# A gated cross-attention and feed-forward stack: another order on ScalarE, VectorE and GpSimd in the second attention's loop, and small row transfers issued by ScalarE

## The chip, the cores and the metric

The kernel runs on one core of a Trainium2 chip. The metric is the device time of one execution in microseconds (us). Each engine of the core (PE or TensorE, DVE or VectorE, ACT or ScalarE, POOL or GpSimd, SP or SyncE) works through its own list of instructions in order, and a semaphore wait in that list holds everything behind it on that engine.

## The reference, cut to what matters

```python
x = x + tanh(g_xattn[0]) * L0_attention(layernorm(x), ctx)   # 16 heads of 8, rotary, 256 queries and keys
x = x + tanh(g_ffn[0])   * L0_ffn(layernorm(x))              # 8-bit activations, ternary weights, 256 -> 1024 -> 256
x = x + tanh(g_xattn[1]) * L1_attention(layernorm(x), ctx)   # 16 heads of 128, 4 key/value heads, RMS norms of q and k
x = x + tanh(g_ffn[1])   * L1_experts(layernorm(x))          # 32 experts, best 6 of a softmax router, shared expert

# L1_attention, per batch of 128 tokens:
q = rms_norm((x @ Wq).reshape(S, 16, 128)); k = rms_norm((ctx @ Wk).reshape(S, 4, 128)); v = ctx @ Wv
probs = softmax(q @ k.T / sqrt(128)); out = (probs @ v).reshape(S, 2048) @ Wo
```

There are 16 batches of 128 tokens with 256 channels, all in float32 but for the pieces that are exact in bfloat16.

## The kernel before

Three blocks follow one another. The **first attention** (`layer0_attention`) takes the batches through a software pipeline: in one step, batch i+3 is projected, i+1 is scored for its row maxima, i is scored again with the maxima as three extra rows of the stacked operand and then exponentiated, and i-1 is mixed and merged. A step has 16 sub-steps `v`. The maxima go this way: DVE reduces scores (L492), POOL cuts the maxima into three bfloat16 parts (L692 to L698), PE turns them (L340, at v = 2), ACT copies them out (`rows_out`, L619, at v = 3), and POOL issues two transfers (`place_top`, L703) that put them into rows 48 to 50 and 112 to 114 of `q_stack`. PE waits for both transfers at v = 7, ahead of the first product of the second scoring.

The **middle block** (`middle_layers`) is a pipeline too, one batch per step, 17 steps. In step i four things run side by side on all engines:

- the second attention's projections of batch i+1 (called `first`): keys and values, then four groups of queries `g` = 0 to 3 of four heads. For each of the five projections ACT squares it (L1503), DVE sums (`power_of`, L1364), POOL takes the inverse root (`inverse_rms`, L1573 and L1575), DVE scales (`norm`, L1368), PE turns it (L1236) and ACT copies it out (L1509 for keys, L1512 for queries). The value projection is copied out by ACT (L1536) and frees the PSUM bank that PE's first query projection writes
- the second attention's scores and mixing of batch i (`second`): scores on PE (L1247), maxima (`top`, L1375), exponents on ACT (L1519, four instructions a group), the division (`invert` and `weigh`, L1382 and L1387), turn (L1261), copy (L1394), mixing (L1267), copy (L1556), output projection (L1277)
- the feed-forward of batches i+4 (`quant`), i+3 (`up`) and i+2 (`down`): the input is rounded by ACT (`round_x`, L895) and POOL (`whole_x`, L925); the hidden layer comes in four pieces of 256, each by PE (`gate_up`, L821), ACT (`curve_of`, L906) and DVE (`multiply` L855, `hide` L862), and the next piece's products wait for the `hide` of the one before, since all share one PSUM bank; the hidden layer is rounded by ACT (`round_hidden`, L910) and by POOL in two halves (`whole_hidden`, L931)
- the router of batch i-1 (`third`), and for batch i-2 (`fourth`) the six indirect transfers that send its rows to the experts (L1071), two at a time on POOL in g = 1, 2 and 3, from step 2 on.

The last block runs the experts. The order on each engine is the order in which `step` writes it; nothing reorders it.

## Time and profile before

| | us |
|---|---|
| median of 3 runs | 1354.0 (1351.18 to 1354.6) |
| the profiled execution, its own time | 1348.11 |
| its span, first to last instruction | 1346.2 |
| PE busy | 1218.7 (91%) |
| DVE, ACT, POOL busy | 824.9 (61%), 634.9 (47%), 623.6 (46%) |
| PE's granted clock, mean | 0.990 |

The first attention ends at about 325 us, the middle block lies between 335 and 935 us, and the experts take the rest. A busy time here is a union of an engine's instructions; what an engine loses shows as the idle time before an instruction, with the engine that ended it.

### The profile page before, as it was taken

Reading aid. Unit: us, or ns where it says so; the run is one execution under the profiler, and the core shown is the slowest. Engines: PE = TensorE matmul, PEld = TensorE weight load, DVE = VectorE, ACT = ScalarE, POOL = GpSimd, SP = SyncE. Lnnn points to the kernel's source line nnn. Section 1 sums busy time; section 2 is a strip of 40 time slices with the busy share of each in tenths; the row PEclk is TensorE's granted clock in tenths of the full one; section 3 lists DMA queues with packets and bytes.
Section 4 is the critical chain, followed back from the end, with each engine's and each line's share of the span. In section 5 each row is a group of like instructions: output and inputs, shape, how many; then the busy total and the mean of one; then the engine's idle time right before and its main releaser. Section 6 shows DMA issues by size and latency. Waiting matters only on the chain. (4 is left out here: it accounts for less than half of the span.)

```text
span 1346.2 us, 25079 instructions
## 1 busy us (share of the span) xinstructions
PE 1218.7 (91%) x7096; PEld 771.1 (57%) x7096; DVE 824.9 (61%) x2200; ACT 634.9 (47%) x1768; POOL 623.6 (46%) x719
## 2 busy tenths in 40 slices
PE   2599999887899999999999999997999999999998
PEld 1234344333466656666566666665777777777775
DVE  6788888884566766676766676654534343333445
ACT  1156677665455555555554545443433333333332
POOL 4334444533332554455454454442336565656561
PEclk9999999989999999999999999999999999999999
DMA  8344454417995020202000000002946666666667
GB/s 309 91 105 117 112 120 110 106 39 223 351 354 170 30 65 21 72 30 64 29 30 29 26 30 23 24 26 94 340 75 106 107 108 104 110 105 108 106 94 203
DMA packets 140842, 146.91 MB, mean 109 GB/s; under 512 B 13544, under 2 KB 132936, under 8 KB 140456
## 3 DMA queue, kind: packets, MB, share of 16 engines
q1 hardware_dynamic: 116648, 114.74, 29.8%
q0 software_dynamic: 24064, 30.57, 13.6%
q8 instruction: 65, 1.06, 0.3%
q14 instruction: 65, 0.53, 0.1%
HBM read 68.70 MB, written 76.16 MB: 108 GB/s over the span
## 5 line engine op out<-in xcount | busy, mean ns | idle before, releaser
L1985 POOL DMA_INDIRECT token_sums<-h_results,h_rows x128 | 197.0, 1539 | 159.1 <-DVE h_results L1964 108.0
L607 ACT ACTIVATE probs<-ps_prob 128x512 f32<-128x512 f32 x256 | 147.8, 597 | 79.0 <-PE ps_prob L302 76.7
L492 DVE TENSOR_REDUCE top<-ps_score 128x2 f32<-128x512 f32 x256 | 168.9, 681 | 17.4 <-PE ps_score L302 15.3
L1813 PE MATMUL h_ps_gu<-w_gu,h_x_t 128*128 x512 | 172.9, 460 | 0.1
L1826 ACT ACTIVATE h_act_gate<-h_ps_gu 128x176 f32<-128x176 f32 x160 | 50.7, 317 | 252.7 <-PE h_ps_gu L1813 252.7
L1947 DVE TENSOR_TENSOR h_h<-h_ps_gu,h_act_gate 128x176 f32<-128x176 f32 x160 | 54.7, 342 | 150.9 <-ACT h_act_gate L1826 144.3
L1803 PE MATMUL h_ps_y<-w_down,h_h_t 88*128 x512 | 134.5, 385 | 0.0
L1215 PE MATMUL g_ps_proj<-w_q,g_x_t 128*128 128x512 f32 x256 | 121.6, 597 | 9.6 <-ACT g_values L1536 9.6
L1277 PE MATMUL g_ps_x<-w_o,g_out_t 128*128 128x256 f32 x512 | 121.3, 380 | 0.9 <-ACT g_out_t L1556 0.9
L302 PE MATMUL ps_score<-k_stack,q_stack 48*128 48x256 bf16 x512 | 95.6, 293 | 25.5 <-DVE top L492 15.7
L1071 POOL DMA_INDIRECT expert_rows<-r_xn,r_send_row x96 | 99.6, 1037 | 37.7 <-issue 24.4
L1813 PEld LDWEIGHTS h_ps_gu<-w_gu,h_x_t 128*128 128x128 f32 x512 | 95.3, 189 | 36.5 <-issue 0.9
L1519 ACT ACTIVATE g_probs<-g_ps_score,g_bias 128x128 f32<-128x128 f32 x248 | 87.7, 375 | 59.9 <-DVE g_bias L1375 59.9
L1964 DVE TENSOR_SCALAR h_results<-h_ps_y,h_weight 128x256 f32<-128x256 f32 x128 | 62.0, 484 | 79.7 <-PE h_ps_y L1803 79.7
L1503 ACT ACTIVATE g_square<-g_ps_proj 128x512 f32<-128x512 f32 x80 | 48.1, 601 | 126.8 <-PE g_ps_proj L1215 123.0
L1573 POOL TENSOR_SCALAR g_inverse<-g_power 128x4 f32<-128x4 f32 x80 | 17.3, 217 | 180.8 <-DVE g_power L1364 179.0
L1277 PEld LDWEIGHTS g_ps_x<-w_o,g_out_t 128*128 128x128 f32 x512 | 92.3, 190 | 11.9 <-ACT g_out_t L1556 2.0
L1803 PEld LDWEIGHTS h_ps_y<-w_down,h_h_t 88*128 88x128 f32 x512 | 86.9, 190 | 9.6 <-issue 0.2
L302 PE MATMUL ps_prob<-q_stack,k_stack 51*128 51x256 bf16 x512 | 91.8, 282 | 0.4
L1364 DVE TENSOR_REDUCE g_power<-g_square 128x4 f32<-128x512 f32 x80 | 54.1, 677 | 55.6 <-ACT g_square L1503 55.6
L1575 POOL TENSOR_TENSOR g_inverse<-g_inverse,minus_half 128x4 f32<-128x4 f32 x80 | 83.1, 1039 | 6.7
L302 PEld LDWEIGHTS ps_score<-k_stack,q_stack 48*128 48x128 bf16 x512 | 32.5, 97 | 92.8 <-DVE top L492 60.7
(253 smaller groups left out, 2519.2 us busy)
## 6 DMA issues: line engine op xcount, KB each, us to landing
expert_rows<-empty SPq DMA_DIRECT2D x3, 6800.0 KB, 25.5
h_rows<-expert_rows SPq DMA_DIRECT2D x128, 136.0 KB, 2.6
stack_scratch<-parts SPq DMA_DIRECT2D x192, 64.0 KB, 2.1
w_gu<-in_d_gu SPq DMA_DIRECT2D x32, 352.0 KB
q_stack<-stack_scratch SPq DMA_DIRECT2D x32, 192.0 KB, 3.3
k_stack<-stack_scratch SPq DMA_DIRECT2D x32, 192.0 KB, 4.3
expert_rows<-empty SPq DMA_DIRECT2D x1, 5848.0 KB, 43.2
w_down<-in_d_down SPq DMA_DIRECT2D x8, 704.0 KB
```

The costliest lines, as they stand in the source:

```text
L302: mm = pe.matmul(ps[:, k * N0:(k + 1) * N0], stationary[rows, slot, pair + k, half * P:(half + 1) * P], moving[rows, slot, pair + k, :], s ...
L492: dve.tensor_reduce(top[:, b % 2, half, j, 2 * couple:2 * couple + 2], ps_score[j][:, :].rearrange("p (k n) -> p k n", k=2), AX, ALU.max). ...
L607: act.activation(probs[:, couple % 2, half, j], ps_prob[j][:, :].rearrange("p (k n) -> p k n", k=2), ACT.Exp, scale=float(HD0) ** -0.5).th ...
L1071: pool.indirect_dma_start(keep.rows[0:IDLE_ROW, :], bass.IndirectOffsetOnAxis(ap=r.send_row[:, b % 2, k:k + 1], axis=0), r.xn[:, b % 2, :] ...
L1215: mm = pe.matmul(to[:, :], x_t[:, c, :], w_q[:, c, (n - 1) * WIDTH:n * WIDTH], start=(c == 0), stop=(c == KD - 1))
L1277: mm = pe.matmul(ps_x[:, 0:D], out_t[:, g % 2, h, :], w_o[:, SHARE * g + h, :], start=(g == 0 and h == 0), stop=(g == GROUPS - 1 and h == ...
L1519: op = act.activation(probs[:, g % 2, h, :], score_bank(b, g)[:, h * P:(h + 1) * P], ACT.Exp, bias=bias[:, g % 2, h:h + 1], accum_out=sums ...
L1575: pool.tensor_tensor(inverse[:, n % 2, :], inverse[:, n % 2, :], keep.minus_half[:, 0:SHARE], ALU.pow).then_inc(inv_step, 1)
L1803: mm = pe.matmul(ps_y[y % 2][:, 0:D].unsqueeze(1), h_t[0:width, j % 2, k, :], down_weights(j, k), start=(k == 0 and first), stop=(k == len ...
L1813: mm = pe.matmul(ps_gu[s % 2][:, 0:2 * FE].unsqueeze(1), x_t[:, (turns(s) - 1) % 2, k, :], up_weights(s, k), start=(k == 0), stop=(k == KE ...
L1964: dve.tensor_scalar(results[:, n % 4, :], ps_y[y % 2][:, 0:D], weight[:, n % 4, :], None, ALU.mult).then_inc(y_read, 1)
L1985: pool.indirect_dma_start(keep.sums[n % 2][:, :], bass.IndirectOffsetOnAxis(ap=rows[:, n % ROWS_AHEAD, :].bitcast(U32)[:, ROW_TOKEN:ROW_TO ...
```

## The change

In the first attention the two transfers of `place_top` are issued by ACT, after the exponent of sub-step 3, where POOL issued them. In the middle block's step:

- ACT: `round_hidden` stands behind the copy of the values, where it stood ahead of the copy of the turned x. In g = 0 and 1 the exponents of group g+1 stand ahead of the squares (in g = 2 they stay behind). In g = 2 `round_x` stands behind the second `curve_of`
- DVE: the second piece's `multiply` and `hide` stand together behind `norm` of g = 3; they stood ahead of `invert` and behind `weigh`
- POOL: the first `inverse_rms` stands ahead of the first half of `whole_hidden`.

```diff
--- before.py
+++ after.py
@@ -86,6 +86,7 @@
 VALUES = 5
 UNITS = 2 * PAIRS
 LAG = 7
+ROWS_AT = 3
 BESIDE = HD0 + 1
 EARLY = 4
 
@@ -607,6 +608,12 @@
                 act.activation(probs[:, couple % 2, half, j], ps_prob[j][:, :].rearrange("p (k n) -> p k n", k=2), ACT.Exp,
                                scale=float(HD0) ** -0.5).then_inc(prob_read, 1)
 
+            def place_top(b):
+                act.wait_ge(top_rows_ready, b + 1)
+                for j in range(2):
+                    act.dma_start(q_stack[64 * j + STACK:64 * j + STACK + 3, b % SLOTS, :, :],
+                                  top_rows[24 * j:24 * j + 24, :]).then_inc(top_in[b % SLOTS], 16)
+
             def outs_out(b, part):
                 act.wait_ge(mixed_half, 2 * COUPLES * b + 4 * part + 4)
                 after(act, outs_t, 2 * b - 1 + part)
@@ -645,13 +652,15 @@
             def step(i):
                 first, second, third, fourth, fifth = stages(i)
                 for v in range(UNITS):
-                    if third is not None and v == 3:
+                    if third is not None and v == ROWS_AT:
                         rows_out(third)
                     if fourth is not None and v == 9:
                         outs_out(fourth, 1)
                     b, u = unit_of(v, third, fourth)
                     if b is not None:
                         exponent(b, u)
+                    if third is not None and v == ROWS_AT:
+                        place_top(third)
                     if fourth is not None and v == 1:
                         outs_out(fourth, 0)
                     if first is not None and v == 11:
@@ -697,12 +706,6 @@
                 pool.wait_ge(split_step, 4 * b + 5)
                 pool.tensor_tensor(cut(2), top_rest[:, :, :], cut(1), ALU.subtract).then_inc(top_split, 1)
 
-            def place_top(b):
-                pool.wait_ge(top_rows_ready, b + 1)
-                for j in range(2):
-                    pool.dma_start(q_stack[64 * j + STACK:64 * j + STACK + 3, b % SLOTS, :, :],
-                                   top_rows[24 * j:24 * j + 24, :]).then_inc(top_in[b % SLOTS], 16)
-
             def add_bias(b):
                 after(pool, x_done, b)
                 pool.tensor_scalar(x_plus[:, :], keep.x[:, b, :], gate_bm[:, 0:1], None, ALU.add).then_inc(x_plus_ready, 1)
@@ -713,8 +716,6 @@
                     split_top(third)
                 if i > -3 and i + 2 < NB:
                     split_low(i + 2)
-                if third is not None:
-                    place_top(third)
                 if fourth is not None:
                     add_bias(fourth)
                 if first is not None:
@@ -1420,8 +1421,6 @@
                             top(second, g + 1)
                     if third is not None and g == 2:
                         route.best(dve, third)
-                    if up is not None and g == 3:
-                        ffn.multiply(dve, up, 1, ps_f)
                     if down is not None and g == 2:
                         ffn.finish_down(dve, down, 1, ps_f)
                     if quant is not None and g == 1:
@@ -1434,10 +1433,11 @@
                         weigh(second, g)
                     if down is not None and g == 2:
                         ffn.finish_down(dve, down, 2, ps_f)
-                    if up is not None and g == 3:
-                        ffn.hide(dve, up, 1, ps_f)
                     if first is not None:
                         norm(first, g)
+                    if up is not None and g == 3:
+                        ffn.multiply(dve, up, 1, ps_f)
+                        ffn.hide(dve, up, 1, ps_f)
                     if quant is not None and g == 1:
                         ffn.quantise(dve, quant, 3)
                     if third is not None and g == 3:
@@ -1524,8 +1524,6 @@
                 quant, up, down, first, second, third, fourth = stages(i)
                 if second is not None:
                     exponents(second, 0)
-                if down is not None:
-                    ffn.round_hidden(act, down)
                 if first is not None:
                     act.wait_ge(x_turned, first + 1)
                     after(act, proj_ready, NP * first)
@@ -1534,9 +1532,13 @@
                     act.wait_ge(v_ready, first + 1)
                     after(act, out_ready, GROUPS * (first - 1))
                     act.activation(values[:, first % 2, :], ps_proj[1][:, :], ACT.Copy).then_inc(v_read, 1)
+                if down is not None:
+                    ffn.round_hidden(act, down)
                 for g in range(GROUPS):
                     if third is not None and g == 2:
                         route.exponents_row(act, third, ps_turn)
+                    if second is not None and g < 2:
+                        exponents(second, g + 1)
                     if first is not None:
                         squares(first, g + 1)
                     if g == 0 and up is not None:
@@ -1545,7 +1547,7 @@
                         ffn.hidden_out(act, down, ps_f)
                     if g >= 2 and up is not None:
                         ffn.curve_of(act, up, 2 * g - 4, ps_f)
-                    if second is not None and g + 1 < GROUPS:
+                    if second is not None and g == 2:
                         exponents(second, g + 1)
                     if first is not None:
                         turned_out(first, g)
@@ -1556,10 +1558,10 @@
                         act.activation(out_t[:, g % 2], mix_bank(second, g)[:, :].rearrange("p (h n) -> p h n", h=SHARE), ACT.Copy).then_inc(out_read, 1)
                     if third is not None and g == 0:
                         route.turned_row(act, third, ps_turn)
+                    if g >= 2 and up is not None:
+                        ffn.curve_of(act, up, 2 * g - 3, ps_f)
                     if g == 2 and quant is not None:
                         ffn.round_x(act, quant)
-                    if g >= 2 and up is not None:
-                        ffn.curve_of(act, up, 2 * g - 3, ps_f)
                 if first is not None:
                     turned_out(first, GROUPS)
 
@@ -1580,10 +1582,10 @@
                     ffn.scale_out(pool, down)
                 if third is not None:
                     route.deviation(pool, third)
+                if first is not None:
+                    inverse_rms(first, 0)
                 if down is not None:
                     ffn.whole_hidden(pool, down, 0)
-                if first is not None:
-                    inverse_rms(first, 0)
                 for g in range(GROUPS):
                     if first is not None:
                         inverse_rms(first, g + 1)
```

ACT in a full step of the middle block, from the exponents of group 0 to the copy that follows the keys' one. Before:

```order
L1519 ACTIVATE g_probs,g_sums<-g_ps_score,g_bias 128x128 x4
L910 ACTIVATE f_hidden<-f_hidden,f_h_mult 128x1024
L1532 ACTIVATE g_x_t<-g_ps_turn 128x256
L1503 ACTIVATE g_square<-g_ps_proj 128x512
L1536 ACTIVATE g_values<-g_ps_proj 128x512
L1503 ACTIVATE g_square<-g_ps_proj 128x512
L900 ACTIVATE f_x_int_t<-g_ps_f 128x256
L1519 ACTIVATE g_probs,g_sums<-g_ps_score,g_bias 128x128 x4
L1509 ACTIVATE g_k_t<-g_ps_turn,g_k_weight 128x512
L1556 ACTIVATE g_out_t<-g_ps_mix 128x512
L984 ACTIVATE r_x_t<-g_ps_turn 128x256
```

and now:

```order
L1519 ACTIVATE g_probs,g_sums<-g_ps_score,g_bias 128x128 x4
L1530 ACTIVATE g_x_t<-g_ps_turn 128x256
L1503 ACTIVATE g_square<-g_ps_proj 128x512
L1534 ACTIVATE g_values<-g_ps_proj 128x512
L911 ACTIVATE f_hidden<-f_hidden,f_h_mult 128x1024
L1519 ACTIVATE g_probs,g_sums<-g_ps_score,g_bias 128x128 x4
L1503 ACTIVATE g_square<-g_ps_proj 128x512
L901 ACTIVATE f_x_int_t<-g_ps_f 128x256
L1509 ACTIVATE g_k_t<-g_ps_turn,g_k_weight 128x512
L1558 ACTIVATE g_out_t<-g_ps_mix 128x512
```

The rounding of the hidden layer (`f_hidden`, 1024 wide) went behind the values (`g_values`), and the second four exponents went ahead of the squares of the first query group.

The end of g = 2 and start of g = 3 of the same step, from ACT's copy of the turned group 1 to its next squares. Before:

```order
L1512 ACTIVATE g_q_t<-g_ps_turn 128x512
L1556 ACTIVATE g_out_t<-g_ps_mix 128x512
L895 ACTIVATE f_xn<-f_xn,f_x_inv 128x256
L906 ACTIVATE f_curve<-g_ps_f,f_gate_scale 128x256
L1503 ACTIVATE g_square<-g_ps_proj 128x512
```

and now:

```order
L1512 ACTIVATE g_q_t<-g_ps_turn 128x512
L1558 ACTIVATE g_out_t<-g_ps_mix 128x512
L907 ACTIVATE f_curve<-g_ps_f,f_gate_scale 128x256
L896 ACTIVATE f_xn<-f_xn,f_x_inv 128x256
L1503 ACTIVATE g_square<-g_ps_proj 128x512
```

The rounding of the next batch's x (`f_xn`) and the second piece's curve (`f_curve`) changed places. DVE at the same place, from the first piece's `f_hidden` on. Before:

```order
L862 SCALAR_TENSOR_TENSOR f_hidden<-f_curve,f_gate_scale,g_ps_f 128x256
L855 SCALAR_TENSOR_TENSOR f_curve<-f_curve,g_ps_f 128x256
L1382 RECIPROCAL g_sums_inv<-g_sums 128x4
L1387 TENSOR_TENSOR g_probs<-g_probs,g_sums_inv 128x512
L862 SCALAR_TENSOR_TENSOR f_hidden<-f_curve,f_gate_scale,g_ps_f 128x256
L1368 TENSOR_TENSOR g_square<-g_ps_proj,g_inverse 128x512
L1020 CAST r_xn<-r_best_expert 128x6
L1023 SCALAR_TENSOR_TENSOR r_best_sum<-r_total,r_best_sum 128x1
```

and now:

```order
L863 SCALAR_TENSOR_TENSOR f_hidden<-f_curve,f_gate_scale,g_ps_f 128x256
L1383 RECIPROCAL g_sums_inv<-g_sums 128x4
L1388 TENSOR_TENSOR g_probs<-g_probs,g_sums_inv 128x512
L1369 TENSOR_TENSOR g_square<-g_ps_proj,g_inverse 128x512
L856 SCALAR_TENSOR_TENSOR f_curve<-f_curve,g_ps_f 128x256
L863 SCALAR_TENSOR_TENSOR f_hidden<-f_curve,f_gate_scale,g_ps_f 128x256
L1021 CAST r_xn<-r_best_expert 128x6
L1024 SCALAR_TENSOR_TENSOR r_best_sum<-r_total,r_best_sum 128x1
```

The second `f_curve` (`multiply`) went from ahead of the division to behind `g_square` (`norm`), where `f_hidden` (`hide`) now follows it.

ACT in a step of the first attention, around the copy of the maxima's rows. Before:

```order
L613 ACTIVATE outs<-ps_o 128x256
L607 ACTIVATE probs<-ps_prob 128x512
L619 ACTIVATE top_rows<-ps_qk 48x256
L607 ACTIVATE probs<-ps_prob 128x512 x6
L613 ACTIVATE outs<-ps_o 128x256
```

and now:

```order
L620 ACTIVATE outs<-ps_o 128x256
L608 ACTIVATE probs<-ps_prob 128x512
L626 ACTIVATE top_rows<-ps_qk 48x256
L608 ACTIVATE probs<-ps_prob 128x512
L614 DMA q_stack<-top_rows 3x8x256 x2
L608 ACTIVATE probs<-ps_prob 128x512 x5
```

The two transfers stand between the exponents of sub-steps 3 and 4. POOL's list has no transfer left in this block; its other instructions there keep their order.

## Rows read from the trace of the kernel before

**Rows 1.** Middle block: length, busy PE, PEld, DVE, ACT, POOL, clock, DMA, GB/s

```profile
335.00:935.00 600.00, 549.96 (x2768) 364.92 (x2768) 387.24 (x1039) 301.57 (x924) 277.25 (x371) 0.99 0.26 80
```

**Rows 2.** PE's waits in one step, 620.63 to 657.98: total, times, longest us

```profile
PE g_ps_f L821 <- DVE f_hidden L862: 1.3, 2, 1.0
```

**Rows 3.** POOL's L925, 430 to 800 us: durations min/median/max, first and last start

```profile
L925 POOL TENSOR_SCALAR f_x_int<-f_xn x10: 861/862/864, 460.1 to 796.3; 128x256 bf16<-128x256 f32 x10
```

**Rows 4.** Timeline, first third of a step: start, length, what [idle before]

```profile
622.35 1.88 PE L1222 MATMUL g_ps_proj<-w_v,g_ctx_t 128*128 128x512 f32 x4
623.23 1.16 ACT L910 ACTIVATE f_hidden<-f_hidden,f_h_mult 128x1024 f32<-128x1024 f32 x1
...
625.01 0.62 ACT L1536 ACTIVATE g_values<-g_ps_proj 128x512 f32<-128x512 f32 x1
...
625.77 1.95 PE L1215 MATMUL g_ps_proj<-w_q,g_x_t 128*128 128x512 f32 x4 [0.66 <-ACT g_values L1536]
...
628.52 0.37 ACT L1519 ACTIVATE g_probs<-g_ps_score,g_bias 128x128 f32<-128x128 f32 x1
...
629.16 1.13 PE L1267 MATMUL g_ps_mix<-g_weights_t,g_values 128*128 128x512 f32 x2 [0.18 <-DVE g_weights_t L1394]
...
629.89 0.72 ACT L1509 ACTIVATE g_k_t<-g_ps_turn,g_k_weight 128x512 f32<-128x512 f32 x1
...
630.66 0.44 PE L978 MATMUL g_ps_turn<-identity,r_xn 128*128 128x128 f32 x2 [0.38 <-ACT g_k_t L1509]
```

**Rows 5.** Timeline, last third of the same step

```profile
644.74 1.02 PE L1267 MATMUL g_ps_mix<-g_weights_t,g_values 128*128 128x512 f32 x2
645.60 0.60 PE L821 MATMUL g_ps_f<-ternary,f_x_int_t 128*128 128x256 bf16 x4
...
646.29 0.50 ACT L895 ACTIVATE f_xn<-f_xn,f_x_inv 128x256 f32<-128x256 f32 x1
646.69 0.47 ACT L906 ACTIVATE f_curve<-g_ps_f,f_gate_scale 128x256 f32<-128x256 f32 x1
646.88 0.86 POOL L925 TENSOR_SCALAR f_x_int<-f_xn 128x256 bf16<-128x256 f32 x1 [1.65 <-ACT f_xn L895]
...
647.73 0.69 DVE L1387 TENSOR_TENSOR g_probs<-g_probs,g_sums_inv 128x512 f32<-128x512 f32 x1
...
648.96 0.60 PE L821 MATMUL g_ps_f<-ternary,f_x_int_t 128*128 128x256 bf16 x4 [1.04 <-DVE f_hidden L862]
...
652.18 1.04 POOL L1575 TENSOR_TENSOR g_inverse<-g_inverse,minus_half 128x4 f32<-128x4 f32 x1
...
654.00 0.66 PE L1236 MATMUL g_ps_turn<-identity,g_square 128*128 128x128 f32 x4
```

**Rows 6.** Durations of two instructions over the whole span: min/median/max

```profile
L940 POOL TENSOR_SCALAR rstd<-moments x16: 232/690/707, 321.9 to 869.1; 128x1 f32<-128x1 f32 x16
```
```profile
L1387 DVE TENSOR_TENSOR g_probs<-g_probs,g_sums_inv x64: 679/691/704, 367.4 to 924.9; 128x512 f32<-128x512 f32 x64
```

**Rows 7.** The maxima's transfers: issue time, who waited, time to landing

```profile
L703 POOL DMA_DIRECT2D q_stack<-top_rows x32: 567/601/931, 66.6 to 308.6; - x32
...
  PE ps_score L302: 3.9, 6
...
DMA to landing us min/median/max: 2.0/2.3/3.5
```

**Rows 8.** SP's transfers into the same stacks: issue time, time to landing

```profile
L209 SPq DMA_DIRECT2D q_stack<-stack_scratch x32: 307/386/1774, 35.8 to 275.8; - x32
...
DMA to landing us min/median/max: 2.8/3.8/5.4
```

**Rows 9.** Timeline of the first attention around one pair of these transfers

```profile
176.92 1.20 ACT L607 ACTIVATE probs<-ps_prob 128x512 f32<-128x512 f32 x2
...
177.32 1.20 POOL L703 DMA_DIRECT2D q_stack<-top_rows  x2 [0.49 <-ACT top_rows L619]
...
179.48 1.08 ACT L607 ACTIVATE probs<-ps_prob 128x512 f32<-128x512 f32 x2 [1.36 <-PE ps_prob L302]
```

## The prediction

> **What bounds the kernel now.** I read the busy time by stretch first: in the middle block PE works 549.96 of 600.00 us and no other engine more than 387.24, at a granted clock of 0.99, so the block is PE's list plus the 50 us in which PE stands [rows 1]. Then PE's waits in one step, of which the largest is for DVE's `hide`, 1.3 us in two waits [rows 2]; ACT's two copies below follow. Then that step in order of time, for each wait what the releasing engine did before. Steps repeat: POOL's L925 starts 10 times from 460.1 to 796.3 us [rows 3], so a step takes 336.2 / 9 = 37.36 us and ten of them are full, with all the batches' roles filled. What the change can take from a full step is bounded by its PE waits.
>
> **The values.** PE's product for the values ends at 622.35 + 1.88 = 624.23, but ACT copies them only at 625.01, because `round_hidden` (623.23, 1.16 us) and two more instructions stand ahead; PE's first query projection starts at 625.77 after 0.66 us of waiting [rows 4]. With `round_hidden` behind, the copy can start at about 624.25 and ends at 624.87, before PE's preceding work ends (625.77 - 0.66 = 625.11). The wait goes whole: -0.65 us. `round_hidden` then ends at 626.0, and POOL's first half of `whole_hidden` is 1.8 us later; its second half, which PE needs, stands behind an `inverse_rms` as before, and I find it done some 0.1 us before PE asks. This cover is thin.
>
> **The keys' copy.** From the start of the mixing product (629.16) to the turn of the router's row (630.66) PE takes 1.50 us; the same product takes 645.60 - 644.74 = 0.86 us where nothing waits behind it [rows 4, 5]. The rest, 0.64 us, is ACT, which runs four exponents (628.52 to 629.89) ahead of the copy of the keys (629.89, 0.72 us) [rows 4]. Now the exponents stand ahead of the squares. Their maxima are there at about 625.9, ACT is free from `round_hidden` at 626.0, and 1.37 us later, at 627.4, the squares start, 0.3 us after their product (625.11 + 1.95 = 627.06). The copy of the keys then ends at about 629.0, and PE, at 629.16 - 0.65 + 0.86 = 629.37, does not wait. Another -0.64 us, so PE is 1.3 us ahead a third of the way through the step. In g = 1 the squares wait 0.3 us for the same reason; what hides it is that ACT's next product for PE, the turned hidden layer, is as I find it some 2 us early.
>
> **The second piece.** Here the saving is visible and I think most of it is lost again. PE waits 1.04 us at 648.96 for `hide` [rows 5], behind `round_x`, `curve_of`, `multiply`, the division and `hide`. Counted from the mixing product at 644.74 (called +0): the curve started at +1.95 and starts now at +1.55, where `round_x` started, and ends at +2.02. `multiply` and `hide`, some 0.42 and 0.48 us, end at about +3.05, and PE can go at +3.2, where it went at +4.22. That is -1.0 us at this place.
>
> What is late next is POOL. Its L925 waits for `round_x` and started at +2.14 (646.88), and its next root for `norm` of the last group ended at 652.18 + 1.04 = 653.22, +8.48; the 6.34 us between hold L925, two instructions for a deviation (L940, L942), two indirect transfers and the root, without a gap that is not its own issue. PE turned the last group at 654.00, +9.26, straight behind [rows 5]. So POOL already set the end of this section, and `round_x` is now 0.40 us later. Against it stands L940: it takes 0.690 us in the middle and 0.232 at least [rows 6], and in full steps it follows L925's end (647.74) while DVE's division (`weigh`) runs from 647.73 for 0.69 us [rows 5]. The division now runs 2 to 3 us before L940, so I give back 0.44 us. New end of the section: 9.26 + 0.40 - 0.44 = +9.22. The 1.0 us at the second piece thus becomes 0.04, and PE waits some 1 us for the last `norm` in its place.
>
> A full step: -0.65 - 0.64 - 0.04 = -1.33 us, ten steps -13.3 us. The others by the same terms: step 1, in which POOL sends nothing, 1.3 + 1.0; step 12, without `round_x`, 1.3 + 0.5; step 0 the second piece alone, 1.0; step 13 0.65 and step 14 0.35; the first and last 0. Together -6.1 us. If POOL were no bound at all the ten full steps would give 2.3 us each, -23; if L940 stayed long, 0.9 each, -9.
>
> **The transfers of the maxima.** POOL's issues take 0.601 us each, the pair starts at 177.32, and a transfer lands 2.3 us after its issue began [rows 7, 9]: the second at 177.92 + 2.3 = 180.2. PE waits for it 3.9 us in 6 steps [rows 7]; in the other ten its own wait for DVE ends at the same time, so an earlier landing gives nothing there. On ACT the exponent ahead of them ends at 177.5 [rows 9]. SP's issues into the same stacks take 0.386 us in the middle and land after 3.8 us, of rows eight times as long [rows 8]. The price is bounded by these: at best the issues run beside the exponent and the second lands 0.6 us sooner, which takes back the 3.9 us; at worst two issues of 0.60 us and 3.8 us to landing, 177.5 + 0.6 + 3.8 = 181.9, 1.7 us later in 16 steps, +27. I take 0.4 us for an issue and POOL's 2.3 for the flight, nearest because it is the same transfer: 177.5 + 0.4 + 2.3 = 180.2, no later than before, with a little less spread: -1.5 us. The time that ACT spends issuing, 0.8 to 1.2 us, lies in the 1.36 us in which it waits for PE before the next exponent but one [rows 9]. POOL gains 1.2 us per step that nothing waits for.
>
> The Trainium skill (DMA: Bandwidth & Descriptors, "Issuing engines are not separate DMA queues") says that transfers from any engine run on the same 16 DMA engines, so that another issuer saves issue time only. By that rule the flight stays and this term is between 0 and -1.5.
>
> **Sum.** -13.3 - 6.1 - 1.5 = -20.9 us from the profiled execution's 1348.1, which gives 1327.2. That execution is 5.9 us below the median of the runs shown, 1354.0; from the median the same difference gives 1333.
>
> **Rivals.**
> - POOL is no bound. If its list between L925 and the root finds a shorter way, the second piece's 1.0 us stays: -23 - 6 - 2 = -31, 1323. Against it speaks that POOL's stretch has no hole. Chance 0.13.
> - The first third gives only one of its two terms, or the order ACT gets makes it stand for the maxima with the squares behind: `whole_hidden` late by 0.5 us and more, a step -0.5: -5 - 3 - 1 = -9, 1345. The cover of 0.1 us speaks for it. Chance 0.15.
> - DVE stands behind POOL. POOL's first `whole_hidden` (1.5 us) would now start within 0.1 us of DVE's division of group 0. If DVE had to stand until it ended, PE's turn would be 1.2 us late in 13 steps: -20.9 + 15.6 = -5, 1349. Over the whole span the division takes 679 to 704 ns in 64 instances [rows 6], which shows no such stand, but a delay of its start would not show in a duration. Chance 0.07. The Trainium skill (SBUF — State Buffer, "Who interferes with whom") has the rule: a DVE instruction with two inputs in SBUF and a GpSimd one that reads SBUF exclude each other, and the first to start holds the ports. L940 beside the division agrees with its one half [rows 6]; the other half, DVE behind POOL, no row here shows.
> - Slower. The landings on ACT's queue come late at v = 7 of the first attention. At 1.7 us in 16 steps the sum is -19.4 + 27 = +8, 1362. It decides from 19.4 / 16 = 1.2 us of lateness per step. Only the flights of rows eight times as long speak for it. Chance 0.07.
> - The waits go elsewhere in the step and all is absorbed: PE's list as long as before, within 4 us. Chance 0.05.
>
> The forecast as summed, -13 to -27 us, has 0.53. A measurement tells 0.3%, 4 us, from no change. Faster by more: 0.53 + 0.13 + 0.15, and most of the 0.07, less something for what I have not seen: 0.83. Within 4 us 0.09, slower 0.08. The range takes the sum's own bounds and the two weaker cases: 1318 to 1347.
>
> **What would show it.** In the changed kernel's trace: a full step of 36.0 us where it was 37.36; no PE wait for the copy of the values, nor for the keys' copy; at the second piece's products a wait of 0.2 us or none where it was 1.04; instead a wait of about 1 us of PE's last turn (L1236) for DVE's `norm`, and of that for POOL's root, with POOL busy without a hole from L925 on; L940 at 0.25 us in full steps. In the first attention the steps' length unchanged, ACT's two transfers landing about where POOL's did. The forecast is wrong if the full step stays above 37 us, if POOL shows a hole ahead of its last root, or if the first attention becomes longer by more than 2 us.

## The result, and the profile after

| | before | changed |
|---|---|---|
| median | 1352.59 (1349.3 to 1354.6, 4 runs) | 1318.14 (1316.6 to 1321.34, 4 runs) |
| profiled execution, its own time | 1348.11 | 1316.6 |
| its span | 1346.2 | 1314.7 |

The ratio is 0.9753, with a 95% interval of 0.9733 to 0.9773. The change makes the kernel faster by 2.5%, 34 us between the medians and 31.5 us between the two profiled spans. The forecast was 1333, a gain of 21 us, in a range from 1318 to 1347: the direction and the place were right, and the gain came out half as large again. The median lies inside the range by 0.14 us, while the four runs behind it spread over 4.7 us, so that the range held is partly luck.

Where the 31.5 us came from, in the two traces (PE's first key projection starts at 335.45 us before and 329.98 after; the last `x_tokens` of the middle block at 932.92 and 901.44):

| stretch | forecast | measured |
|---|---|---|
| ten full steps of the middle block | 10 x -1.33 = -13.3 | 10 x -1.84 = -18.4 |
| the rest of the middle block | -6.1 | -7.6 |
| everything ahead of it | -1.5 | -5.5 |
| the experts | 0 | 0 |

The middle block of the changed kernel by the same view as [rows 1]: length, busy PE, PEld, DVE, ACT, POOL, clock, DMA, GB/s.

```profile
329.98:901.44 571.46, 540.07 (x2767) 365.48 (x2767) 386.74 (x1032) 302.57 (x923) 274.48 (x370) 0.99 0.27 83
```

PE now stands 31 us in this block, where it stood 50 in the 600 us of [rows 1]. POOL's L926 starts ten times, so the full step is (767.9 - 448.3) / 9 = 35.51 us where it was 37.36 [rows 3] (37.35 in the tables below, taken from PE's first key projection of one step to that of the next):

```profile
L926 POOL TENSOR_SCALAR f_x_int<-f_xn x10: 867/867/868, 448.3 to 767.9; 128x256 bf16<-128x256 f32 x10
```

PE's waits in one full step, from 600.66 to 636.17 us, where [rows 2] has the largest of before:

```profile
PE g_ps_turn L1237 <- DVE g_square L1369: 1.0, 1, 1.0
PE g_ps_mix L1268 <- DVE g_weights_t L1395: 0.3, 1, 0.3
PE g_ps_f L822 <- DVE f_hidden L863: 0.3, 1, 0.3
```

The waits for the values and for the keys' copy are gone, the one of 1.0 us for the second piece too, and in its place stands one of 1.0 us for the `norm` of the last group. That is the exchange the prediction named. The timeline of the first third of that step is to be read against [rows 4]:

```profile
604.30 0.60 ACT L1534 ACTIVATE g_values<-g_ps_proj 128x512 f32<-128x512 f32 x1 [0.25 <-PE g_ps_proj L1223]
...
604.79 1.14 ACT L911 ACTIVATE f_hidden<-f_hidden,f_h_mult 128x1024 f32<-128x1024 f32 x1
604.85 0.36 POOL L1575 TENSOR_SCALAR g_inverse<-g_power 128x4 f32<-128x4 f32 x1 [2.69 <-DVE g_power L1365]
605.04 1.96 PE L1216 MATMUL g_ps_proj<-w_q,g_x_t 128*128 128x512 f32 x4
...
605.30 1.02 POOL L1577 TENSOR_TENSOR g_inverse<-g_inverse,minus_half 128x4 f32<-128x4 f32 x1
...
606.00 0.69 DVE L1388 TENSOR_TENSOR g_probs<-g_probs,g_sums_inv 128x512 f32<-128x512 f32 x1
...
606.40 1.66 POOL L932 TENSOR_SCALAR f_h_int<-f_hidden 128x512 bf16<-128x512 f32 x1
```

ACT copies the values as soon as PE has them, and PE's first query projection (605.04) follows without a gap. POOL takes the keys' root first and rounds the hidden layer behind it. The last third, against [rows 5]:

```profile
625.22 0.51 ACT L896 ACTIVATE f_xn<-f_xn,f_x_inv 128x256 f32<-128x256 f32 x1
...
625.82 0.87 POOL L926 TENSOR_SCALAR f_x_int<-f_xn 128x256 bf16<-128x256 f32 x1 [2.01 <-ACT f_xn L896]
625.82 0.48 DVE L863 SCALAR_TENSOR_TENSOR f_hidden<-f_curve,f_gate_scale,g_ps_f 128x256 f32<-128x256 f32 x1
...
626.45 0.60 PE L822 MATMUL g_ps_f<-ternary,f_x_int_t 128*128 128x256 bf16 x4
...
626.76 0.23 POOL L941 TENSOR_SCALAR rstd<-moments 128x1 f32<-128x1 f32 x1
...
629.24 0.99 POOL L1072 DMA_INDIRECT expert_rows<-r_xn,r_send_row  x1 [0.30 <-issue]
...
630.57 1.04 POOL L1577 TENSOR_TENSOR g_inverse<-g_inverse,minus_half 128x4 f32<-128x4 f32 x1
...
632.39 0.66 PE L1237 MATMUL g_ps_turn<-identity,g_square 128*128 128x128 f32 x4 [1.03 <-DVE g_square L1369]
```

PE starts the second piece's follower without a wait; from L926 on POOL has no idle time but its own issue; L941 takes 0.23 us where it took 0.69 [rows 6]; PE waits 1.03 us for what POOL's root releases.

### The profile page after: what moved, and what is told of

It is laid out like the page before. It is cut to its first block and busy times, and to the rows that moved or that the text cites. A ratio compares the mean times of both kernels' runs of the same rounds, so it can differ in the third digit from the quotient of the medians.

```text
span 1314.7 us, 25079 instructions
## 1 busy us (share of the span) xinstructions
PE 1209.8 (92%) x7096; PEld 770.4 (59%) x7096; DVE 826.3 (63%) x2200; ACT 636.1 (48%) x1768; POOL 601.7 (46%) x687
## 3 DMA queue, kind: packets, MB, share of 16 engines
q8 instruction: 65, 1.06, 0.3%
## 5 line engine op out<-in xcount | busy, mean ns | idle before, releaser
L320 PE MATMUL ps_o<-probs,values 128*32 128x256 f32 x1024 | 83.7, 399 | 0.4 <-ACT probs L608 0.4
L1558 ACT ACTIVATE g_out_t<-g_ps_mix 128x512 f32<-128x512 f32 x62 | 37.0, 597 | 92.2 <-PE g_ps_mix L1268 92.2
```

Source lines behind the costliest of these rows:

```text
L320: mm = pe.matmul(ps_o[32 * q:32 * q + 32, couple // 2, 0:N0], values[:, b % VALUES, column:column + 32], probs[:, couple % 2, m, j, k, :], ...
```

## The experiments

Each kernel was timed 4 to 10 times beside the kernel before, and the ratio is to that kernel. "Step" is a full step of the middle block (37.35 before, 35.51 changed). For some kernels three parts of a step are given: PE's start of the mixing product of g = 2 after the step's start; from there to PE's last turn, the **section**; and from there to the next step, the **tail**.

| kernel | median us | ratio, 95% interval | step | to the mixing product | section | tail |
|---|---|---|---|---|---|---|
| before | | | 37.35 | 24.11 | 9.27 | 3.97 |
| changed | 1318.14 | 0.9753 [0.9733, 0.9773] | 35.51 | 22.65 | 9.08 | 3.78 |
| first_only | 1348.03 | 0.9943 [0.9923, 0.9964] | 37.35 | | | |
| middle_only | 1324.24 | 0.9779 [0.9755, 0.9803] | 35.48 | 22.66 | 9.05 | 3.78 |
| values_only | 1380.49 | 1.0216 [1.0187, 1.0245] | 39.2 | | | |
| values_root | 1343.08 | 0.9938 [0.9916, 0.9960] | 36.58 | 23.34 | 9.26 | 3.97 |
| exponents_only | 1343.83 | 0.9932 [0.9904, 0.9960] | 36.76 | 23.52 | 9.27 | 3.97 |
| piece_only | 1346.84 | 0.9957 [0.9941, 0.9974] | 36.84 | 24.02 | 9.06 | 3.78 |
| before_sends_early | 1352.10 | 1.0009 [0.9992, 1.0026] | 37.35 | 24.11 | 9.07 | 4.17 |
| sends_early | 1311.05 | 0.9681 [0.9656, 0.9705] | 34.82 | 22.65 | 7.98 | 4.19 |
| round_x_first | 1316.53 | 0.9723 [0.9698, 0.9748] | 35.23 | 22.65 | 8.73 | 3.85 |
| whole_hidden_first | 1362.69 | 1.0084 [1.0052, 1.0116] | 38.8 | | | |
| tokens_by_pool | 1318.08 | 0.9746 [0.9728, 0.9764] | 35.50 | | | |
| early_by_pool | 1324.69 | 0.9786 [0.9752, 0.9820] | 35.48 | | | |

### The two blocks apart

first_only is the kernel before with the diff's hunks in `layer0_attention` alone, middle_only with those in `middle_layers` alone.

> The kernel before with only the first attention's part of the change: ACT issues the maxima's transfers. Theory (the middle block gave 25 us, this part 6): the whole kernel is 5 to 7 us faster than before; the steps of the first attention are 15.15 us without the longer ones of before (16.32, 15.86), and the pause between the last instruction of the block and the first of the next is 0.3 us where it was 2.95. Rival (the part gives what the prediction had, 1.5 us, and the rest came from the clock or from the spread of runs): 0 to 2 us faster, pause as before. The middle block's full step stays 37.35 us under both.

> The kernel before with only the middle block's part. Theory: 26 to 29 us faster than before, full step 35.51 us, first attention as before with a pause of 2.95 us at its end. Rival (the parts help each other): under 23 us.

Both theories hold. The middle block's part gives 2.2% (28.9 us between the medians) and a step of 35.48 us, the first block's 0.6%; together they make the change. So the first block's part was worth 8 us by the ratio (5 to 10 by the interval; the two medians lie 5.1 us apart), well over the 1.5 forecast. In the trace of first_only the pause is 0.40 us and the middle steps of the first attention take 15.15 or 15.16 us, while the middle block's full step stays 37.35.

### The middle block's edits one by one

values_only takes one edit over to the kernel before:

```diff
                 if second is not None:
                     exponents(second, 0)
-                if down is not None:
-                    ffn.round_hidden(act, down)
...
                     act.activation(values[:, first % 2, :], ps_proj[1][:, :], ACT.Copy).then_inc(v_read, 1)
+                if down is not None:
+                    ffn.round_hidden(act, down)
```

> Against the kernel before, only `round_hidden` moves behind the copy of the values on ScalarE. If the term is as forecast, TensorE's 0.66 us wait for the values goes whole and the full step falls by 0.65 us, from 37.35 to 36.7; 10 full steps and three others give 8 us, so 1345. If the later rounding makes the halves of `whole_hidden` late, part comes back as a wait for the turned hidden layer and the step falls by less than 0.3 us. The changed kernel showed 0.77 us at this place: if that is the edit's own, the step is 36.6.

It missed both: 28 us slower than before. The wait for the values did go (PE's first query projection starts at +4.38 us, as in the changed kernel). The timeline of one step of this kernel shows what came instead (start, length, what, [idle before]):

```profile
640.82 1.14 ACT L910 ACTIVATE f_hidden<-f_hidden,f_h_mult 128x1024 f32<-128x1024 f32 x1
...
642.02 0.69 DVE L1387 TENSOR_TENSOR g_probs<-g_probs,g_sums_inv 128x512 f32<-128x512 f32 x1
642.04 2.04 POOL L931 TENSOR_SCALAR f_h_int<-f_hidden 128x512 bf16<-128x512 f32 x1 [3.76 <-ACT f_hidden L910]
...
644.44 1.04 POOL L1575 TENSOR_TENSOR g_inverse<-g_inverse,minus_half 128x4 f32<-128x4 f32 x1
...
645.51 0.69 DVE L1368 TENSOR_TENSOR g_square<-g_ps_proj,g_inverse 128x512 f32<-128x512 f32 x1 [2.80 <-POOL g_inverse L1575]
...
646.26 0.66 PE L1236 MATMUL g_ps_turn<-identity,g_square 128*128 128x128 f32 x4 [2.68 <-DVE g_square L1368]
```

POOL stands 3.76 us for `round_hidden`, while the keys' `g_power`, which its next instruction needs, has been ready since 640.88 (DVE's L1364 ran from 640.19 for 0.69 us). The keys' root ends at 645.48, and PE waits 2.68 us. Half of the full steps pay again. By stretch (columns as in [rows 1]), the 5 us around that wait in this step and in the next:

```profile
645.00:650.00 5.00, 3.74 (x14) 2.58 (x15) 2.62 (x5) 1.88 (x5) 2.91 (x4) 0.73 0.79 155
...
685.00:690.00 5.00, 3.67 (x19) 2.48 (x20) 3.42 (x8) 1.94 (x6) 2.91 (x4) 1.00 0.00 0
```

The granted clock is 0.73 in the one (between the levels of 2.4 and 1.2 GHz, so part of it at 1.2) and 1.00 in the other. In the slow one the mixing product takes 1.67 us instead of 1.13 and the eight products of the scores 1.92 instead of 1.06, and steps of 40.06 and 38.39 us alternate. The two stretches also differ in their transfers (DMA share 0.79 and 0.00), but that is not what decides: five microseconds of a later step, from 723.45 us on, have a clock of 0.74 at a share of 0.01.

values_root adds to values_only the change's move on POOL:

```diff
+                if first is not None:
+                    inverse_rms(first, 0)
                 if down is not None:
                     ffn.whole_hidden(pool, down, 0)
-                if first is not None:
-                    inverse_rms(first, 0)
```

> Against the kernel before, `round_hidden` behind the values on ScalarE, and on GpSimd the keys' `inverse_rms` ahead of the first half of `whole_hidden`. The move on ScalarE alone made the full step 39.2 us long (before 37.35): TensorE waited 2.7 us for the keys' `norm`, whose root stood behind a `whole_hidden` that had become later. Theory: the move on GpSimd removes exactly this wait; what stays is the values' term, the full step 36.6 to 36.7, time 1345. Rival: `whole_hidden`, now later still, holds the turned hidden layer on TensorE, and the step stays above 37.3.

The theory holds: 36.58, a step 0.77 us shorter, all of it ahead of the mixing product. whole_hidden_first is the opposite test, the changed kernel with only this move undone:

> The changed kernel with the move on GpSimd undone: the first half of `whole_hidden` again ahead of the keys' `inverse_rms`. Theory from the move of the values alone: the keys' root comes 2.5 us and more late, TensorE waits for the keys' `norm` about 2.7 us, part of it given back by the other moves, and the full step is 37 to 38 us (changed kernel 35.5), time 1335 to 1355. Rival: with the exponents moved too, the keys' chain has room, and the step grows by 0.5 us or less.

The full steps take between 38.0 and 39.7 us, 38.8 in the mean, 3.3 us longer than in the changed kernel. The theory has the cause and the wait right and the price too small: it had 37 to 38 us a step and at most 1355 us, and 1362.69 was measured. PE's waits in 37 us of it:

```profile
PE g_ps_turn L1237 <- DVE g_square L1369: 3.7, 2, 2.7
PE g_ps_f L822 <- DVE f_hidden L863: 0.3, 1, 0.3
```

The 2.7 us is the keys' `norm` again, the other 1.0 the last group's. Without the move on POOL the whole change would have been slower than before, by 0.8%.

exponents_only moves the exponents of groups 1 and 2 ahead of the squares:

```diff
+                    if second is not None and g < 2:
+                        exponents(second, g + 1)
                     if first is not None:
                         squares(first, g + 1)
...
-                    if second is not None and g + 1 < GROUPS:
+                    if second is not None and g == 2:
                         exponents(second, g + 1)
```

> Against the kernel before, only the exponents of groups 1 and 2 move ahead of the squares on ScalarE. Theory: the keys' copy is no longer behind four exponents, the step falls by 0.64 us to 36.7, time 1345. Rival: with `round_hidden` still ahead of the values, ScalarE is not free 1.2 us earlier, the exponents push the squares and so the keys' copy back, and the step falls by 0.3 us or less, so that the two edits need each other.

The first theory holds. The step is 0.59 us shorter, PE's wait for the keys' copy is gone, and this edit does not need the one on the values: 24.11 becomes 23.52 ahead of the mixing product and nothing else moves.

piece_only takes the second piece's edits, on ACT and DVE:

```diff
                     if third is not None and g == 2:
                         route.best(dve, third)
-                    if up is not None and g == 3:
-                        ffn.multiply(dve, up, 1, ps_f)
...
-                    if up is not None and g == 3:
-                        ffn.hide(dve, up, 1, ps_f)
                     if first is not None:
                         norm(first, g)
+                    if up is not None and g == 3:
+                        ffn.multiply(dve, up, 1, ps_f)
+                        ffn.hide(dve, up, 1, ps_f)
...
+                    if g >= 2 and up is not None:
+                        ffn.curve_of(act, up, 2 * g - 3, ps_f)
                     if g == 2 and quant is not None:
                         ffn.round_x(act, quant)
-                    if g >= 2 and up is not None:
-                        ffn.curve_of(act, up, 2 * g - 3, ps_f)
```

> Against the kernel before, only the second piece changes: `curve_of` ahead of `round_x` on ScalarE, `multiply` and `hide` behind `norm` on VectorE. Theory of GpSimd as the bound of the section: TensorE's wait of 1.0 us for `hide` goes, one of about 1 us for the last `norm` comes, and the full step is 37.15 to 37.35 (before 37.35); only steps 0, 1 and 12 gain, some 2 us in all, 1351. Rival, the piece itself was the bound: the full step 36.3, 1341.

The measured step of 36.84 lies between the two. The largest of PE's waits in one step:

```profile
PE g_ps_turn L1236 <- DVE g_square L1368: 1.0, 1, 1.0
PE g_ps_proj L1215 <- ACT g_values L1535: 0.6, 1, 0.6
PE g_ps_turn L978 <- ACT g_k_t L1508: 0.4, 1, 0.4
```

The exchange of one wait for the other is there, and yet 0.52 us remain: 0.10 ahead of the mixing product, 0.21 in the section, 0.19 in the tail. values_root, exponents_only and piece_only add up, 0.77 + 0.59 + 0.52 = 1.88 us, to what middle_only shows, 1.87.

### Whether POOL sets the end of the section

sends_early is the changed kernel with the indirect transfers of g = 2 sent in g = 1; before_sends_early does the same to the kernel before:

```diff
-                    if fourth is not None and g:
+                    if fourth is not None and g % 2:
...
-                        route.send(pool, fourth, (2 * g - 2, 2 * g - 1))
+                        route.send(pool, fourth, (0, 1, 2, 3) if g == 1 else (4, 5))
```

> The changed kernel with two of the six indirect transfers of a step moved on POOL's list: four in g = 1 and two in g = 3, none in g = 2. Theory (POOL's list from the rounding of x to the root of the last group sets the end of the step): PE's wait for the last norm, 1.03 us, falls to 0.1 or less, the full step to 34.5 to 34.7 us, the kernel 8 to 11 us faster than the changed one. Rival (DVE or ACT is as late as POOL at that place): the step falls by less than 0.3 us, under 3 us in all. A second rival: POOL, now busy in g = 1, is late with the root of group 3, and the step gets longer.

> The kernel before with four of its six indirect transfers sent in g = 1, none in g = 2 and two in g = 3. In the changed kernel the same move took 0.7 us from the full step. If GpSimd was the bound of the section already in the kernel before, the step falls here by 0.5 us or more, to under 36.9. If before the second piece's wait of 1.04 us was the bound and GpSimd just behind it, it falls by 0 to 0.3 us, to 37.05 to 37.35, time 1350 to 1353.

In the changed kernel the section shortens by 1.10 us, the tail gives 0.41 back, and the step falls by 0.69: POOL was the bound there. The theory had 34.5 to 34.7 us a step and 8 to 11 us in all; the step is 34.82 and the medians lie 7 us apart, since the tail takes part of it back. In this kernel PE's waits in one step are these, and the one for `norm` is gone:

```profile
PE g_ps_mix L1268 <- DVE g_weights_t L1395: 0.3, 1, 0.3
PE g_ps_f L822 <- DVE f_hidden L863: 0.3, 1, 0.3
PE g_ps_turn L1199 <- DVE r_hits L1050: 0.2, 1, 0.2
```

In the kernel before, the same edit gives nothing, as its second theory has it. Its section falls by 0.20 us and its tail grows by 0.20, with this new wait in the tail:

```profile
PE g_ps_turn L1198 <- DVE r_hits L1049: 0.2, 1, 0.2
```

So before the change POOL did set the end of the section, by 0.2 us, but the end of the step was set by DVE's list, in the tail. What POOL's list alone allows lay 0.2 us earlier: in piece_only, whose DVE is done sooner, the tail takes 3.78 us instead of 3.97. sends_early, at 1311.05 us, is the fastest of all: 3.2% below before, and 7 us below the changed one.

round_x_first is the changed kernel with `round_x` ahead of the second `curve_of` again, to shift POOL's start in the section alone:

```diff
+                    if g == 2 and quant is not None:
+                        ffn.round_x(act, quant)
                     if g >= 2 and up is not None:
                         ffn.curve_of(act, up, 2 * g - 3, ps_f)
-                    if g == 2 and quant is not None:
-                        ffn.round_x(act, quant)
```

> The changed kernel with round_x ahead of the second curve again, as before. Theory (POOL's list bounds the step's end): POOL's rounding starts 0.4 us sooner and the full step falls by 0.2 to 0.4 us to some 35.2 us, although the second piece is 0.4 us later: 2 to 4 us faster than the changed kernel. Rival (the second piece bounds): the step grows by 0.2 to 0.4 us, 2 to 4 us slower.

The step is 35.23, by 0.28 us shorter, and the section 8.73 where it was 9.08: POOL's L926 starts 0.36 us earlier after the mixing product (2.14 instead of 2.50), and the section follows it. In steps 0 and 1, in which POOL sends nothing, the section is 0.4 us longer for it (8.05 and 8.37 instead of 7.65 and 7.98). Step 1 grows by as much, from 34.85 to 35.25. Step 0 is 34.29 instead of 32.96, but most of that lies ahead of the mixing product and is no work of this edit: with the changed kernel's middle block, tokens_by_pool has 33.71 there and early_by_pool 33.64. This part of the change therefore costs in full steps and pays in the first ones; the two medians lie 1.6 us apart, which their ranges (1315.57 to 1317.22 and 1316.6 to 1321.34) hardly tell.

### The first attention's block

A step there, from one copy of the maxima to the next, took 15.15 us at the shortest before, and 15.15 after. Before, 4 of the 11 middle steps were longer by 0.2 us and more (15.39, 16.32, 15.86, 15.35); after, none is above 15.28. This gives 2.3 us of the 5.5. The trace of before is a mild one, though. In the seven traces in which POOL issues all the maxima's transfers, the eleven middle steps add up to 169.0 (this one) to 173.9 us, 172.5 in the middle; in the six in which ACT issues them, to 166.7 to 167.5, 166.8 in the middle. So 5.7 us is the better figure for the steps.

Between this block and the next there is a pause. The last instruction of POOL in the first block and the first of DVE in the second, in the kernel before and in the changed one:

```profile
329.86 0.56 POOL L76 TENSOR_TENSOR rstd<-rstd,minus_half 128x1 f32<-128x1 f32 x1
...
333.45 0.09 DVE L1346 MEMSET r_before<- 128x32 f32 x1 [3.99 <-PEq L94]
```
```profile
326.25 0.56 POOL L76 TENSOR_TENSOR rstd<-rstd,minus_half 128x1 f32<-128x1 f32 x1
...
327.20 0.09 DVE L1347 MEMSET r_before<- 128x32 f32 x1 [1.36 <-PEq L95]
```

The pause is 3.03 us with POOL's 32 transfers in the block, and 0.40 with none; the seven traces with them all have 3.03, and the five with none 0.40. Not all of these 2.6 us reaches PE. Its first key projection waits for the context, which SP loads right after the pause, in the kernel before and in the changed one:

```profile
333.37 0.92 SPq L1165 DMA_DIRECT2D g_ctx_t<-in_ctx_t  x2
...
335.45 2.08 PE L1213 MATMUL g_ps_proj<-w_k,g_ctx_t 128*128 128x512 f32 x2 [0.50 <-DMA g_ctx_t<-in_ctx_t]
```
```profile
327.12 0.92 SPq L1166 DMA_DIRECT2D g_ctx_t<-in_ctx_t  x2
...
329.98 2.08 PE L1214 MATMUL g_ps_proj<-w_k,g_ctx_t 128*128 128x512 f32 x2 [1.28 <-DMA g_ctx_t<-in_ctx_t]
```

From the issue to the product it takes 2.08 us before and 2.86 after, and POOL's last instruction comes 0.39 us later behind the last copy of the maxima. From that copy to the first key projection it is 28.11 us before and 26.65 after, 1.5 us less; why the context takes longer to arrive stays open. With the 5.7 us of the steps this makes 7.2, next to the 8 us of first_only's ratio.

The remaining 1.7 us of the 5.5 lies in the block's first and last steps, and it is spread: the last three steps together take 54.0 us before and 52.0 after, but 56.5 in first_only and sends_early, where ACT issues the transfers as well, and 51.8 in before_sends_early, where POOL does.

Two kernels ask what the pause hangs on. The first is tokens_by_pool:

```diff
-            sp.dma_start(keep.tokens[:, :], w.tokens).then_inc(keep.tokens_in, 16)
...
+            pool.dma_start(keep.tokens[:, :], w.tokens).then_inc(keep.tokens_in, 16)
```

> The changed kernel with one small load of the program's start (the token numbers) issued by GpSimd and no longer by SyncE. At the end of the first attention's block GpSimd paused 3.03 us when it had issued transfers in that block, and 0.40 us when it had issued none. Theory: the pause belongs to a queue of GpSimd that has been used in the block, however little; one transfer brings 3.0 us back, and the time is 1320.5. Rival: it belongs to the number or the nearness of the transfers; the pause stays at 0.4 and the time at 1318.

The rival is nearer: the pause is 0.49 us, the time unchanged. The second kernel is early_by_pool (with two semaphores of its own for the two issuers):

```diff
-                    if third is not None and v == ROWS_AT:
+                    if third is not None and third >= 8 and v == ROWS_AT:
                         place_top(third)
...
+                if third is not None and third < 8:
+                    place_top(third)
```

> The changed kernel with the maxima's transfers of batches 0 to 7 issued by GpSimd and of 8 to 15 by ScalarE. The pause at the end of the first attention's block was 3.03 us with 32 transfers by GpSimd, 0.48 with one at the program's start and 0.40 with none. If it grows with their number (0.08 us each), 16 of them give 1.7 us, and the time is 1319.5. If it comes from the last ones still being worked on, it stays at 0.4 to 0.5. The first eight row steps should show the kernel before's uneven lengths again, the later ones 15.15 us.

The pause is 1.73 us, what a cost per transfer forecast: 0.40, 0.49, 1.73 and 3.03 us for 0, 1, 16 and 32 transfers by POOL, 0.08 us each, and it does not matter that the last of the sixteen was issued 150 us earlier. The time was missed by 5 us. In the profiled execution, the slowest of the four, this is first of all the steps with POOL's transfers, which are worse than in the profile of before: 19.06, 15.23, 15.17, 15.15, 19.05, 15.48 and 15.70 us. The clock of the first two of these (the columns are those of [rows 1]):

```profile
84.25:103.31 19.06, 17.08 (x153) 6.79 (x151) 14.12 (x28) 11.11 (x23) 7.01 (x12) 0.82 0.37 94
103.31:118.54 15.23, 14.39 (x152) 6.22 (x151) 13.59 (x28) 10.91 (x23) 6.90 (x12) 1.00 0.46 109
```

and the transfers' issues by both engines, with POOL's time to landing:

```profile
L717 POOL DMA_DIRECT2D q_stack<-top_rows x16: 567/601/929, 66.4 to 184.7; - x16
L619 ACTq DMA_DIRECT2D q_stack<-top_rows x16: 728/729/1339, 199.5 to 317.4; - x16
...
DMA to landing us min/median/max: 2.1/2.3/3.8
```

From the copy of the maxima's rows to the first product that needs them it takes 3.68 us when nothing is late. With POOL's transfers it took up to 5.20, and in both steps of 19 us it was 5.17 or more: PE stood 1.5 us, the granted clock of that step fell to 0.82 in the mean, and the step lost 3.9 us. The changed kernel has 3.67 to 3.75 in ten of the eleven middle steps. Another 4.1 us of this execution's length lies in the last three steps (56.0 us, 52.0 in the changed kernel), whose transfers ACT issues in both; that is the spread told of above.

## Why the prediction was right, and where its sizes were off

**The values** (-0.65): -0.77 measured in values_root. The wait of 0.66 went whole, and PE's projection then follows 0.11 us closer. But the term had a condition that the prediction did not price. It followed `whole_hidden` only to the turned hidden layer, found a cover of 0.1 us there, and took the exchange on POOL for free. That exchange avoids a wait of 2.7 us: with `round_hidden` later, whatever stands behind `whole_hidden` on POOL is late too, and that was the keys' root.

**The keys' copy** (-0.64): -0.59, as argued. The argument that ACT must be free from `round_hidden` first was not needed.

**The second piece** (-0.04): -0.52, and this is the term that was mis-sized most. Its mechanism is confirmed: the wait of 1.04 us goes, one of 1.03 for the last `norm` comes, POOL runs without a hole, L940 falls by 0.46. The sum for the section was 9.22 and it measures 9.08: besides -0.46 for L940, POOL's second indirect transfer takes 0.99 instead of 1.10, and `round_x` costs 0.36 instead of 0.40. The larger part lies outside the section, where no term was written: 0.10 ahead of the mixing product and 0.19 in the tail. The prediction held that POOL already set the end of the section, which is so by 0.2 us, and took this end for that of the step. before_sends_early shows that the step's end was DVE's: the fourth piece followed the second, its `multiply` came 0.4 us behind PE's last turn (654.42 to 654.00) and what stood behind it on DVE, down to `r_hits` and the next maxima, ended late. With the second piece 1.0 us earlier, the tail is 0.19 us shorter, and the next step's first exponents come 0.1 us earlier. That DVE's `r_hits` is the releaser of PE's turn in the tail is what the waits of the two kernels with early sends show; the 0.1 us at the start I read from the order of DVE's list, and no run isolates it.

**L940** was given back 0.44 us for DVE's division beside it: 0.46 in the traces. The rival that DVE would stand behind POOL did not come in the changed kernel: at that place POOL always starts behind the division. Where the two met, POOL paid: `whole_hidden`, 1.50 us elsewhere, took 1.66 when it began 0.40 us after the division (606.40 and 606.00), and 2.04 in values_only when it began 0.02 us after it, while the division kept its 0.69. Where POOL starts about 1.1 us ahead, as with the second half of `whole_hidden` in the changed kernel, DVE is not held:

```profile
610.34 1.50 POOL L932 TENSOR_SCALAR f_h_int<-f_hidden 128x512 bf16<-128x512 f32 x1
...
611.48 0.69 DVE L1388 TENSOR_TENSOR g_probs<-g_probs,g_sums_inv 128x512 f32<-128x512 f32 x1
612.09 0.68 DVE L1369 TENSOR_TENSOR g_square<-g_ps_proj,g_inverse 128x512 f32<-128x512 f32 x1
```

The division starts 0.36 us before POOL's instruction ends and takes its usual 0.69. It is another matter when the division starts right behind POOL. One step of values_only has this order, and there the division takes 1.01 us:

```profile
407.26 1.51 POOL L931 TENSOR_SCALAR f_h_int<-f_hidden 128x512 bf16<-128x512 f32 x1 [3.51 <-ACT f_hidden L910]
407.41 1.01 DVE L1387 TENSOR_TENSOR g_probs<-g_probs,g_sums_inv 128x512 f32<-128x512 f32 x1
```

One step of whole_hidden_first shows the same (1.00 us, 0.16 us behind POOL). So the rival's mechanism exists, at 0.3 us and not the whole rest of POOL's instruction. The Trainium skill (SBUF — State Buffer, "Who interferes with whom") says that whichever instruction starts first holds the shared ports and the other stands until it is done. The trace agrees for DVE first. For POOL first it agrees in part: the division that starts 0.15 us behind POOL loses 0.3 us, where a stand until POOL's end at 408.77 would have cost about 1.4. The one that starts 1.14 us behind shows no stand: held until 611.84, the division would have ended at 612.53, and the next instruction of DVE started at 612.09.

**The other steps** (-6.1): -7.6. Steps 0, 1, 12 and 13 gained 1.87, 2.96, 2.15 and 1.30 us (forecast 1.0, 2.3, 1.8 and 0.65). What the forecast lacks lies mostly ahead of the mixing product and not in the second piece. In step 1 that part fell by 1.88 us, 1.04 of it in values_root and 0.84 in exponents_only, where 1.3 were written. In step 13 it fell by 1.31, where only the values had a term. In step 0 it is 0.8 us of the spread told of under round_x_first. The fill step ahead of step 0 gave 0.5. The last stretch, from the last key projection on, had a gain of 0.35 written and lost 1.1 us: after an idle of 2.15 us, which PE had before the change too, eight products of the output projection took 3.51 us where they take 1.9, at a granted clock of 0.66 in the five microseconds:

```profile
890.81 3.51 PE L1278 MATMUL g_ps_x<-w_o,g_out_t 128*128 128x256 f32 x8
```
```profile
890.00:895.00 5.00, 4.74 (x14) 3.58 (x15) 1.81 (x6) 0.69 (x4) 0.00 (x0) 0.66 0.00 0
```

The change is not to blame for it. This stretch takes 54.0 us before and 55.1 after, but 53.4 in tokens_by_pool, whose middle block is the changed kernel's, and 55.6 in first_only, whose middle block is the old one.

**The transfers** (-1.5): -5.5 in the traces. The issue on ACT takes 0.729 us, not the estimated 0.4 and more than POOL's 0.601 [rows 7], but as forecast it costs nothing, since it starts 0.40 us after the rows' copy began and lies beside the exponent: the first pair in sight starts at 176.03, where ACT's exponent runs from 175.89 to 176.48. No landing is recorded for ACT's queue, so its flight stays unknown; the first product shows that it is in time. The prediction looked at the median landing, called the rest "a little less spread" and wrote 1.5 us of the 3.9 that PE waits in this one trace. The steps gave 2.3 us against that trace and 5.7 between the middles of the two sets of traces, and the pause between the blocks, 1.5 us net, was in no term. The other 1.7 of the 5.5 us are spread. The sign that ACT's transfers would land where POOL's did could not be read.

The Trainium skill (DMA: Bandwidth & Descriptors, "Issuing engines are not separate DMA queues") would have the issuer change only the time of issue, and the term between 0 and -1.5. The traces disagree on both counts: the issue on ACT takes longer and the steps are shorter all the same, since the late arrivals went with the issuer, and so did the pause of 0.08 us per transfer. The Trainium skill (SBUF — State Buffer, "Who interferes with whom") has a rule that could explain the first: GpSimd can be starved of port time to write a transfer's descriptors while VectorE runs in a two-port mode. No trace here shows VectorE's mode, and no run separates this from other causes.

**The rivals.** The absorbed case and the slower one did not happen. The case "POOL is no bound" had forecast -31 us, and 31.5 came; that is chance. Its full steps had 23 us and gave 18.4, and a first attention with 5.5 us instead of 2 filled the gap. The case is wrong, since sends_early finds POOL bounding by 0.69 us a step. With its full 1.0 us at the second piece a step was to be 37.36 - 2.3 = 35.1, and it was 35.51.

## What to carry to other kernels

When an instruction is moved back on one engine, follow it through every engine that waits for it, and ask what is queued behind the waiter; here the move on ScalarE was worth -0.77 us a step with its partner on GpSimd and +1.9 without it. A bound found at one place of a step is not yet the step's: look whether the next step's first instruction hangs on that engine, or on another list that ends just behind it. Price a transfer by its latest landing, not by the median, where a wait of PE ends on it. And do not take one trace for the kernel where lengths move from execution to execution: here the trace of before was the mildest of seven.

## What the runs showed of the hardware

- A block that ends after plain transfers issued by GpSimd paused 0.40 us with none, 0.49 with 1, 1.73 with 16 and 3.03 with 32 of them; the last of the 16 had been issued 150 us earlier.
- Transfers issued by GpSimd landed 2.0 us after their issue at the least, 2.3 in the median and up to 3.5 in the trace of before and 4.3 in that of piece_only, and their lateness moved from execution to execution. With the same transfers issued by ScalarE the eleven middle steps took 166.7 to 167.5 us instead of 169.0 to 173.9, though their issue takes 0.729 us instead of 0.601.
- A VectorE division with both inputs in SBUF and a GpSimd instruction that reads SBUF held each other up: GpSimd's took 2.04 us instead of 1.50 when it began 0.02 us behind, 1.66 when it began 0.40 behind; VectorE's took 1.01 instead of 0.69 when it began 0.15 behind, and 0.69 when it began 1.14 behind.
- A stand of PE of 1.5 us in the first attention came twice in early_by_pool with a step of 19.06 and 19.05 us instead of 15.15; the granted clock of both was 0.82 in the mean. In the middle block the same wait of 2.7 us was followed by a clock of 0.73 in one step and of 1.00 in the next: in values_only the full steps alternated between 40.05 and 38.39 us, and in whole_hidden_first the long and the short ones came without such an order.
